# FFN weights quantized into a layout with the contraction tile innermost, in a transformer layer on eight cores

**Profiler page.** How to read it: one execution, slowest core, us unless ns; L and a number is a source line. 1 busy time by engine, 2 the same in 40 slices (tenths; PEclk the granted TensorE clock), 3 DMA queues, 4 the chain that set the end, 5 groups by cost and what they waited for, 6 DMA issues and landing times.

```text
span 4418.7 us, 70522 instructions; the slowest of 8 cores (4395.3 to 4418.7 us)
## 1 busy us (share of the span) xinstructions
PE 4149.4 (94%) x25728; PEld 2129.5 (48%) x25728; DVE 2575.5 (58%) x2924; ACT 1825.3 (41%) x1964; POOL 519.1 (12%) x630
## 2 busy tenths in 40 slices
PE   4799999899987899999999999999999999999999
PEld 1334444343433566666666664444444444444444
DVE  4766778667876788888887834611155511551141
ACT  2414211321114899999999975100333003300300
POOL 1022344113220000000000000011000110011011
PEclk8899999999998999999999999999999999999999
DMA  8755555566667554545547637398445964476465
GB/s 206 242 135 158 140 129 135 151 162 157 158 167 196 176 193 174 197 171 184 190 156 221 206 107 212 107 248 221 153 153 166 234 211 153 158 223 210 158 191 178
DMA packets 246573, 782.86 MB, mean 177 GB/s; under 512 B 56992, under 2 KB 114176, under 8 KB 200672
## 3 DMA queue, kind: packets, MB, share of 16 engines
q1 hardware_dynamic: 149440, 591.45, 42.0%
q0 software_dynamic: 36320, 119.51, 13.3%
q10 hardware_dynamic: 60480, 67.38, 5.1%
HBM read 646.16 MB, written 176.16 MB: 186 GB/s over the span
## 4 chain that ended last, share of the span: by engine, by line
PE 71%; DMA 9%; DVE 9%; issue 5%; POOL 3%; ACT 2%; SPq 1%; DVEq 0%; ACTq 0%; POOLq 0%
PE psum L916 19%; PE psum L900 15%; PE psum L817 9%; PE psum L796 9%; PE psum L772 6%; PE psum L873 5%; PE psum L847 5%; PE psum L769 3%; DMA qin<-w1h 3%; DMA xn_h<-xnb 3%; POOL stage L433 3%; DMA q_t<-stage 2%; ACT pt L1038 2%; DVE qout L1182 1%; DVE qam L1166 1%
## 5 line engine op out<-in xcount | busy, mean ns | idle before, releaser
L1038 ACT ACTIVATE pt<-psum,cneg 128x1024 bf16<-128x1024 f32 x1024 | 1106.5, 1118 | 118.1 <-PE psum L817 114.4
L1366 DVE TENSOR_REDUCE pam<-g 128x128 bf16<-128x4096 bf16 x32 | 229.1, 7160 | 554.5 <-ACT g L1098 476.7
L1182 DVE TENSOR_TENSOR qout<-qin,qsc 128x2048 bf16<-128x2048 int8 x128 | 505.1, 3946 | 64.2 <-DMA w1q<-qout 48.1
L900 PE MATMUL psum<-xlt_b,w1t 128*128 128x512 bf16 x2048 | 442.5, 379 | 0.0
L1106 ACT ACTIVATE h<-psum,b_s 128x512 bf16<-128x512 f32 x64 | 44.1, 689 | 847.6 <-PE psum L916 847.6
L796 PE MATMUL psum<-vh_a,pt 128*128 128x129 bf16 x4096 | 323.8, 220 | 40.2 <-DVE an L1318 40.2
L796 PEld LDWEIGHTS psum<-vh_a,pt 128*128 128x128 bf16 x4096 | 278.0, 98 | 163.1 <-issue 43.2
L772 PE MATMUL psum<-xnt,w_a 128*128 128x512 bf16 x1536 | 338.7, 380 | 8.8 <-DVE rt L1208 8.5
L433 POOL TENSOR_TENSOR stage<-rt 128x512 bf16<-128x512 f32 x192 | 288.7, 1524 | 460.5 <-DVE rt L1208 447.0
L796 PEld LDWEIGHTS psum<-vh_b,pt 128*128 128x128 bf16 x4096 | 276.8, 98 | 126.2 <-issue 5.6
L1391 DVE TENSOR_TENSOR fo<-xft,h 128x512 bf16<-128x512 bf16 x64 | 27.2, 424 | 512.9 <-ACT h L1106 509.6
(11 more groups left out here) (152 smaller groups left out, 5360.9 us busy)
## 6 DMA issues: line engine op xcount, KB each, us to landing
w1t<-w1q SPq DMA_DIRECT2D x192, 512.0 KB, 3.9
qin<-w1h SPq DMA_DIRECT2D x64, 1024.0 KB, 9.8
qin<-w2h SPq DMA_DIRECT2D x64, 1024.0 KB, 7.0
w1q<-qout SPq DMA_DIRECT2D x64, 512.0 KB
w2q<-qout SPq DMA_DIRECT2D x32, 1024.0 KB
w2t_a<-w2q SPq DMA_DIRECT2D x32, 1024.0 KB, 8.0
w2t_b<-w2q SPq DMA_DIRECT2D x32, 1024.0 KB, 7.1
w2t_c<-w2q SPq DMA_DIRECT2D x32, 1024.0 KB, 8.0
```

The source lines that it names most:

```text
L900: mm = t.matmul(bk(RING[(NCI + n) % 8]), w1t[f % 6][:, kt, :], xlt[tb % 2][:, kt, :], start=(kt == 0), stop=(kt == KT - 1))
L1038: sc.activation(pt[:, gp % NPT, :], psum[:, 2 * (gp % 2):2 * (gp % 2) + 2, :].rearrange("p a b -> p (a b)"), AF.Exp, bias=cneg[:, h:h + 1] ...
L1182: v.tensor_tensor(qout[:, :, k * 64:(k + 1) * 64], x8.rearrange("p (o j) -> p j o", j=32), bcast_mid(qsc[:], 32, 64), ALU.mult).then_inc(s ...
L1366: mark(v.tensor_reduce(pam[:], x.rearrange("p j t -> p t j"), AX.X, ALU.max, apply_absolute_value=True))
```

**Timings so far.**

- time, median of 3: 4427.81 us (4420.99 to 4936.56)
- profiled execution: 4420.29 us, span 4418.7 us
- TensorE matmul busy: 4149.4 us (94%)
- VectorE busy: 2575.5 us (58%)
- ScalarE busy: 1825.3 us (41%)
- chain that ended last: PE 71%; DMA 9%; DVE 9%; issue 5%; POOL 3%; ACT 2%
- PE / DVE / ACT busy, 600 to 1200 us (projections): 562.51 / 450.17 / 127.64 us
- PE / DVE / ACT busy, 1780 to 2000 us (attention): 213.56 / 190.51 / 207.97 us
- PE / DVE / ACT busy, 3100 to 4420 us (FFN): 1300.00 / 436.19 / 258.41 us

**Task.**

```python
def mx_quant(x):                       # blocks of 32 along the contraction axis
    xb = x.reshape(s[:-1] + (s[-1] // BLOCK, BLOCK))
    amax = jnp.max(jnp.abs(xb), axis=-1, keepdims=True)
    shared_exp = jnp.floor(jnp.log2(jnp.where(amax > 0, amax, 1.0)))
    scale = jnp.exp2(shared_exp - (BITS - 2))
    q = jnp.clip(jnp.round(xb / scale), -2.0 ** (BITS - 1), 2.0 ** (BITS - 1) - 1) * scale
    ...
def mx_linear(x, W, b):
    return bf16_round(jnp.einsum('btk,ok->bto', mx_quant(x), mx_quant(W)) + b)

xn = _layernorm(x, axis=-1)                                    # 4 x 4096 x 2048
q, k, v = heads(xn @ Wq.T + bq), heads(xn @ Wk.T + bk), heads(xn @ Wv.T + bv)   # then rope on q, k
attn = softmax(q k^T * scale) v @ Wo.T + bo                    # 16 heads of 128
h = mx_linear(gelu(mx_linear(layernorm(xn), W1, b1)), W2, b2)  # W1 8192 x 2048, W2 2048 x 8192
x = x + attn + bf16_round(xn + h)
```

**Change tried.** The quantized weights are stored with the output column outside and the contraction tile inside (`[128, 128, KT]` for `[128, KT, 128]`, and `[128, 128, 32]` for `[128, 32, 128]`), so that VectorE writes them in the order in which it reads, and TensorE loads the 128 columns of a weight tile 16 or 32 elements apart. `qout` becomes two buffers, one for each chunk of a pair, each stored on its own. `QCOST` and `block_parts` set the number of chunks in the projections to 42 instead of 50, and four parts instead of three or four in each of the first 50 blocks of attention.

```diff
-QCOST = 3.35
+QCOST = 4.0
...
     if gq < 50:
-        return (1, 1, 1 + gq % 2)
+        return (1, 1, 2)
     return (1, 1, 3)
...
-    qout = at("qout", [128, 32, 128], BF16, 128)
+    qout = at("qout", [128, 2, 2048], BF16, 128)
...
-    w1b = [at("w1b_a", [128, KT, 128], BF16, 196.25), ...
+    w1b = [at("w1b_a", [128, 128, KT], BF16, 196.25), ...
-    w2t = [at("w2t_a", [128, 32, 128], BF16, 152), ...
+    w2t = [at("w2t_a", [128, 128, 32], BF16, 152), ...
...
             def after_q(c):
                 sy.wait_ge(sem("v_q"), c + 1)
-                if c % 2 == 1:
-                    if c < 64:
-                        pair = c // 2
-                        for s in range(2):
-                            dst = w1q[2 * pair + s].rearrange("(a b) x -> b a x", a=2)
-                            src = qout[64 * s:64 * s + 64].rearrange("b (a x) o -> b a (x o)", a=2)
-                            sy.dma_start(dst, src).then_inc(sem("q_st"), 16)
-                    else:
-                        et, gg = divmod(c // 2 - 32, 2)
-                        sy.dma_start(w2q[et, :, gg * 4096:(gg + 1) * 4096],
-                                     qout[:].rearrange("p a b -> p (a b)")).then_inc(sem("q_st"), 32)
+                k = c % 2
+                if c < 64:
+                    for h in range(2):
+                        dst = w1q[c - k + h, :, k * 1024:(k + 1) * 1024].rearrange("(a b) y -> b a y", a=2)
+                        src = qout[64 * h:64 * h + 64, k, :].rearrange("b (a y) -> b a y", a=2)
+                        sy.dma_start(dst, src).then_inc(sem(f"q_st{k}"), 16)
+                else:
+                    et, gg = divmod(c // 2 - 32, 2)
+                    sy.dma_start(w2q[et, :, gg * 4096 + k * 2048:gg * 4096 + (k + 1) * 2048],
+                                 qout[:, k, :]).then_inc(sem(f"q_st{k}"), 32)
                 load_q(c + 2)
...
-                mm = t.matmul(bk(7), w1b[w % 3][:, kt, :], xl0[:, kt, :], ...
+                mm = t.matmul(bk(7), w1b[w % 3][:, :, kt], xl0[:, kt, :], ...
...
-                mm = t.matmul(..., w1t[f % 6][:, kt, :], xlt[tb % 2][:, kt, :], ...
+                mm = t.matmul(..., w1t[f % NW1][:, :, kt], xlt[tb % 2][:, kt, :], ...
...
-                mm = t.matmul(..., w2t[m % 4][:, k, :], gsl[GSLOT[(tb, a)]][:, k, :], ...
+                mm = t.matmul(..., w2t[m % 4][:, :, k], gsl[GSLOT[(tb, a)]][:, k, :], ...
...
-                    if k == 0 and c >= 2:
-                        v.wait_ge(sem("q_st"), 32 * (c // 2))
-                    v.tensor_tensor(qout[:, :, k * 64:(k + 1) * 64], x8.rearrange("p (o j) -> p j o", j=32),
-                                    bcast_mid(qsc[:], 32, 64), ALU.mult).then_inc(sem("v_q"), 1)
+                    if c >= 2:
+                        v.wait_ge(sem(f"q_st{k}"), 32 * (c // 2))
+                    if c < 64:
+                        out = qout[:, k, :].rearrange("p (a o y) -> p o a y", a=2, y=16)
+                        v.tensor_tensor(out, x8.rearrange("p (o a y) -> p o a y", a=2, y=16),
+                                        bcast_in2(qsc[:], 64, 2, 16), ALU.mult).then_inc(sem("v_q"), 1)
+                    else:
+                        v.tensor_tensor(qout[:, k, :].rearrange("p (o j) -> p o j", j=32),
+                                        x8.rearrange("p (o j) -> p o j", j=32),
+                                        bcast_in(qsc[:], 64, 32), ALU.mult).then_inc(sem("v_q"), 1)
```

More of the change, by code:

```diff
@@ L178 @@
 F2_SEQ = [x for part in F2_PARTS for x in part]
+NW1 = 6
 RING = [0, 7, 1, 2, 3, 6, 4, 5]
@@ L225, in build @@
     xlq_h = dtmp("xlq_h", [T, E], BF16)
-    w1q = dtmp("w1q", [64, 128, KT * 128], BF16)
-    w2q = dtmp("w2q", [KT, 128, 64 * 128], BF16)
+    w1q = dtmp("w1q", [64, 128, 128 * KT], BF16)
+    w2q = dtmp("w2q", [KT, 128, 2 * 128 * 32], BF16)
     acc_h = dtmp("acc_h", [KT, 128, T], F32)
@@ L304, in build @@
     h1s = at("h1s", [128, 2, 512], BF16, 118.125)
-    w1b = [at("w1b_a", [128, KT, 128], BF16, 196.25), at("w1b_b", [128, KT, 128], BF16, 200.25),
-           at("w1b_c", [128, KT, 128], BF16, 120.25)]
+    w1b = [at("w1b_a", [128, 128, KT], BF16, 196.25), at("w1b_b", [128, 128, KT], BF16, 200.25),
+           at("w1b_c", [128, 128, KT], BF16, 120.25)]
     hf32 = at("hf32", [128, E], F32, 172.25)
@@ L318, in build @@
     xlt = [at("xlt_a", [128, KT, 512], BF16, 48), at("xlt_b", [128, KT, 512], BF16, 32)]
-    w2t = [at("w2t_a", [128, 32, 128], BF16, 152), at("w2t_b", [128, 32, 128], BF16, 128),
-           at("w2t_c", [128, 32, 128], BF16, 136), at("w2t_d", [128, 32, 128], BF16, 160)]
-    w1t = [at(f"w1t_{i}", [128, KT, 128], BF16, (144, 148, 168, 172, 176, 180)[i]) for i in range(6)]
+    w2t = [at("w2t_a", [128, 128, 32], BF16, 152), at("w2t_b", [128, 128, 32], BF16, 128),
+           at("w2t_c", [128, 128, 32], BF16, 136), at("w2t_d", [128, 128, 32], BF16, 160)]
+    w1t = [at(f"w1t_{i}", [128, 128, KT], BF16, (144, 148, 168, 172, 176, 180)[i]) for i in range(NW1)]
     g1 = at("g1", [128, 2, 2, 512], BF16, 184)
@@ L381, in bcast_in, with bcast_in2, wait_quantized @@
         return bass.AP(a2d.tensor, a2d.offset, [a2d.ap[0], [1, n], [0, m]])
-    def q_stored(pair):
-        return 32 * (pair + 1)
+    def bcast_in2(a2d, n, m, l):
+        return bass.AP(a2d.tensor, a2d.offset, [a2d.ap[0], [1, n], [0, m], [0, l]])
+    def wait_quantized(eng, pair):
+        for k in range(2):
+            eng.wait_ge(sem(f"q_st{k}"), 32 * (pair + 1))
     def chunk_src(c):
@@ L608, in load_w1b @@
                     sy.wait_ge(sem("t_w"), w - 2)
-                sy.wait_ge(sem("q_st"), q_stored(w // 2))
+                wait_quantized(sy, w // 2)
                 sy.dma_start(w1b[w % 3][:].rearrange("p a b -> p (a b)"), w1q[w]).then_inc(sem(f"w1b_ld{w % 3}"), 16)
@@ L662, in load_w1 @@
                 ot = a * 32 + f % 32
[L663 to L666, removed]
+                if f >= NW1:
+                    sy.wait_ge(sem("t_f"), f - NW1 + 1)
+                sy.dma_start(w1t[f % NW1][:].rearrange("p a b -> p (a b)"),
+                             w1q[ot]).then_inc(sem(f"w1_ld{f % NW1}"), 16)
             def load_w2(m):
@@ L691, in _ @@
                 load_g(1, k)
-            sy.wait_ge(sem("q_st"), q_stored(32))
+            wait_quantized(sy, 32)
             load_w2(0)
@@ L695, in _ @@
                 after_q(c)
-            sy.wait_ge(sem("q_st"), q_stored(63))
+            wait_quantized(sy, 63)
             load_w2(1)
@@ L803, in f1_plain @@
                 for kt in range(KT):
-                    mm = t.matmul(bk(bank), w1b[w % 3][:, kt, :], xl0[:, kt, :], start=(kt == 0), stop=(kt == KT - 1))
+                    mm = t.matmul(bk(bank), w1b[w % 3][:, :, kt], xl0[:, kt, :], start=(kt == 0), stop=(kt == KT - 1))
                 mm.then_inc(sem("t_wx"), 1)
@@ L846, in _ @@
                             t.wait_ge(sem(f"w1b_ld{w % 3}"), 16 * (w // 3 + 1))
-                        mm = t.matmul(bk(7), w1b[w % 3][:, kt, :], xl0[:, kt, :], start=(kt == 0), stop=(kt == KT - 1))
+                        mm = t.matmul(bk(7), w1b[w % 3][:, :, kt], xl0[:, kt, :], start=(kt == 0), stop=(kt == KT - 1))
                     if kt == KT - 1:
@@ L897, in _ @@
                         wait_bank(n)
-                        t.wait_ge(sem(f"w1_ld{f % 6}"), 16 * (f // 6 + 1))
+                        t.wait_ge(sem(f"w1_ld{f % NW1}"), 16 * (f // NW1 + 1))
                         for kt in range(KT):
-                            mm = t.matmul(bk(RING[(NCI + n) % 8]), w1t[f % 6][:, kt, :], xlt[tb % 2][:, kt, :],
+                            mm = t.matmul(bk(RING[(NCI + n) % 8]), w1t[f % NW1][:, :, kt], xlt[tb % 2][:, kt, :],
                                           start=(kt == 0), stop=(kt == KT - 1))
@@ L915, in _ @@
                         for k in range(32):
-                            mm = t.matmul(bk(RING[(NCI + n) % 8]), w2t[m % 4][:, k, :], gsl[GSLOT[(tb, a)]][:, k, :],
+                            mm = t.matmul(bk(RING[(NCI + n) % 8]), w2t[m % 4][:, :, k], gsl[GSLOT[(tb, a)]][:, k, :],
                                           start=(a == 0 and k == 0), stop=(a == 1 and k == 31))
```

**Estimate beforehand.** TensorE waits for VectorE only at the projections' edges, runs almost level with ScalarE in attention and never stops behind it. 4428 us, less 35 ahead of attention, plus 10 for strided loads, gives about 4400 us, range 4350 to 4480 us.

**After the run.** Run time went down by 1.3%.

The changed kernel takes 0.9868 of the time before (95% interval 0.9840 to 0.9897), 1.3% less: 4364.54, 4366.06 and 4367.89 us, against 4420.99 and 4427.81 us. Some executions of every kernel here had a die at a lower granted clock and took longer, and these times leave them out.

A forecast was written before the change was run, and what follows sets the result against it.

The forecast's parts named there:

- The shorter step: Last step of each quantized chunk: about 2.4 us instead of 3946 ns, 1.5 us less for each of 128 chunks.
- The gain ahead of attention: Projections and entry to attention: about half of TensorE's 59.1 us of waits turns into time, 35 us with smaller waits.
- The entry: Entry to attention: matmuls wait 40.2 us for VectorE, part of the 59.1 us that can turn into time.
- The two buffers: Stores of quantized chunks: two output buffers end the 48.1 us of waiting for the previous store.
- The strided loads in attention: Woven loads behind 129-column matmuls: some 38 ns show in 744 steps, 28 us at most, 10 us counted.
- Strided loads behind 512-column matmuls: FFN weight loads behind attention: about 95 ns with the stride, hidden behind a 512-column matmul.
- The strongest case on the other side: Strided load of 235 ns loses 136 us behind attention, about 100 us in woven steps: 4630 us; over 2% slower 0.15.
- The two parts in attention that cancel: Attention: eight chunks of 8.6 us each come from the projections, and the shorter chunk pays for them.

**Why the prediction had the direction right and the size wrong.**

The main cause is VectorE's quantization between the products of the projections. It ran late there, and TensorE waited for it directly and through three other engines. The change takes the last step of a chunk from 3946 to about 2340 ns and eight of 50 chunks out of the projections. With the short step and its layout as the only part of the change the kernel took 0.9921 of the time before, with the smaller number of chunks in the projections as the only part 0.993. Each took 47 to 48 us off the part up to the first matmul of the FFN that is woven into attention; the full change took 55.6 us off it. They overlap, since VectorE has to be made punctual only once.

**The forecast** was 4400 us for 4428, 28 us less. Measured was 1.3% less, ratio 0.9868 (0.9840 to 0.9897), 58 us of 4428; the two profiled executions are 52.4 us apart. The range, 4350 to 4480 us, holds it, and "within 2%" was the class given the highest chance. By the ratio the size forecast is under half of what came.

**The shorter step: right.** It was put at about 2.4 us, from the neighbouring contiguous step over the same 2048 elements (2408 ns). It measured 2389 and 2286 ns.

**The gain ahead of attention: this is the step that failed.** It stood at 35 us: about half of the 59.1 us that TensorE waited for VectorE by name, with some smaller waits, because "only" those could turn into time. Measured were 33.8 us in the projections and 21.8 us at the entry to attention (from its first score matmul to the first woven matmul), 55.6 us. The share of the named waits was about right: they gave 33.6 us of 61.1, as means over the cores, 22.6 to 8.8 us in the projections and 38.5 to 18.7 us at the entry. The "only" was wrong, and the rest came under other names. Waits that name ScalarE fell by 12.6 us. One of them, on core 1, fell from 20.66 to 9.71 us: ScalarE stores what GpSimd has summed from VectorE's rope products and then waits for that store, 24.61 us before and 18.29 us after. GpSimd's sum ahead of that store took 4.78 us beside VectorE's long last step, for a median of 1.27 us. The same projection matmuls took 6.8 us less, 1199.5 to 1192.7 us, with the granted clock on core 1 up from 0.96 to 0.97, between its two levels of 1.2 and 2.4 GHz; what raised it is not shown. Another 2.6 us is in smaller items.

**The entry.** The 40.2 us of waits there were read as VectorE's work. They were also SyncE's order: SyncE stood at the store of the projections' last chunk until VectorE had finished it, so that the transposes of attention's first FFN block, 23 to 24 us of issue, began 24.5 us after attention, and after the change 1.0 us before it. On core 1 VectorE's own wait for the load behind those transposes fell from 18.97 to 6.58 us. Of what TensorE still waits there, the largest piece is VectorE's wait for its next chunk of weights, 12.86 us.

**The two buffers: over-valued.** The 48.1 us wait for the store was counted as room. With the two buffers and the strided loads as the only parts of the change the kernel took 0.9991 (0.9980 to 1.0002) of the time before, 11 us less up to the first woven matmul and 4.5 us more in attention. With stores by pair put back into the changed kernel the wait came back, 51.1 us on core 6 for 50.2 us before the change, and the ratio was 0.9859, no worse than the 0.9868 with two buffers.

**The strided loads in attention: close in cost, short in length.** The forecast expected a load of about 95 ns, from VectorE's ratio of 1.6, and a cost of 10 us. The load went from 98 to 144 ns, a ratio of 1.5, and the cost was 8.2 us: with TensorE reading the same tiles contiguously attention took 1171.7 us for 1179.9. The forecast mixed two measures there, the 57 ns between starts and the length of a load; the ratio is what carried over. The 10 us itself was a choice between 0 and 28 us, and that it came close is in part luck. The median of a woven matmul went from 378 to 387 ns.

**Strided loads behind 512-column matmuls: right.** They were said to be hidden, and are: 2048 F1 matmuls take 442.5 us before and after, with loads of 98 and 144 ns. The strongest case on the other side, a load well over 216 ns, did not come.

The Trainium skill, page "SBUF — State Buffer", section "Door 1: The DMA port swizzle (why `[64,N]` ≈ `[32,N]`)", has a rule for both: memory is read in lines of 16 bytes, and an access that crosses to a new line pays. By that rule each 2-byte weight at a stride of 32 or 64 bytes pays, and so does each int8 value at a stride of 32 bytes; the trace agrees, with 144 ns for 98 and 3946 ns for about 2340. The Trainium skill's page "TensorE: Matmul & The Clock Gate", section "LDWEIGHTS (loading the stationary operand)", puts a load at columns / 1.2 ns, an estimate of 107 ns for 128 columns. The trace has 98 ns for contiguous columns and 144 ns with the stride, and the measurement decides.

**The two parts in attention that cancel.** The sum held no term for VectorE's load in attention, only a remark that the shorter chunk pays for the eight chunks moved there. It does more than that: with contiguous loads attention took 1171.7 us, 5.8 us less than the 1177.5 before, although 86 chunks stand there for 78. With the slow step put back into the changed kernel attention took 1195.2 us for 1179.9, and with the new schedule as the only part of the change 1193.6 us, 16 us more than before. The 5.8 us less and the 8.2 us of the strided loads give the net of +2.4 us.

**What to carry to other kernels.**

A late engine's cost is not the sum of the waits that bear its name: follow the waits that name its neighbours, and the in-order queue that issues its stores, to what released them. When several parts of a change free the same engine, make each part alone as well as taking each away: up to the first woven matmul, taking away any one of the three cost nothing here, and yet two of them brought 47 to 48 us each when alone. A layout that suits the busy vector engine can be paid for by TensorE's weight loads. Here a load of 144 ns was hidden where matmuls start 216 ns apart, and showed in part where they start 57 ns apart.

**What the runs showed of the hardware.**

A load of 128 bf16 columns that lie 32 or 64 bytes apart took 144 ns, the same for both strides, where 128 neighbours took 98 ns. Behind matmuls 216 ns apart it cost nothing measurable over 7168 matmuls: that stretch took 1778.7 to 1779.8 us with contiguous loads and 1780.3 us with the stride. Where it followed a 129-column matmul it cost 11 ns a step and not the whole 46 ns.

VectorE's 2048-element multiply from int8 to bf16 took 2286 ns with both sides in order, 2389 ns with the output in runs of 16 elements, and 3935 ns with the output in order but the read jumping 32 bytes at each element.

GpSimd's 128x512 sum, 1.27 us in the median, took up to 4.8 us in each kernel where VectorE's long step was 3.9 us, and up to 3.3 us where it was 2.3 to 2.4 us. Why the two go together is not shown.
